# Moving the multiplication that scales h's block scales from VectorE to ScalarE in two quantized feed-forwards

## The chip, the cores and the metric

The kernel runs on one core of a Trainium2 chip. The metric is the device time of one execution in microseconds. The engines named below are TensorE (matrix products), VectorE, ScalarE, GpSimd and SyncE (which here only starts DMAs); in rows of the profile they are PE (PEld for its weight loads), DVE, ACT, POOL and SP.

## What is computed

A macaron block over x of shape 4 x 2048 x 256, float32: half a feed-forward, an attention, half a feed-forward, each behind a layernorm without parameters.

```python
x = x + 0.5 * ffn(layernorm(x), w_gate, w_up, w_down)
x = x + attention(layernorm(x), Wq, Wk, Wv)          # one head of 256, causal
x = x + 0.5 * ffn(layernorm(x), w_gate, w_up, w_down)

def ffn(x, w_gate, w_up, w_down):                    # 256 -> 704 -> 256
    h = silu(fp4_linear(x, w_gate)) * fp4_linear(x, w_up)
    return fp4_linear(h, w_down)

def fp4_linear(x, w):                                # both operands through FP4 and back
    return einsum('bsk,nk->bsn', fp4_quant_dequant(x), fp4_quant_dequant(w))
```

`fp4_quant_dequant` cuts the last dimension into blocks of 16, divides each block by its largest magnitude over 6 (at least 1e-12), rounds to the eight magnitudes 0, 0.5, 1, 1.5, 2, 3, 4, 6 and multiplies by the scale again. So a row of h (704 wide) has 44 block scales.

## The kernel before, in words

**Tiles.** The 8192 rows are 64 tiles of 128 rows, taken in 32 pairs. The first feed-forward makes pairs 0 to 31, then comes the attention, then the second feed-forward makes pairs 32 to 63. Each engine has its own program, with the order written out by hand; they meet only in semaphores.

**One pair of a feed-forward.** TensorE makes the gate and up products of a tile (18 matmuls, line 2023), then the down product of the tile four before it (17 matmuls, line 1980). Behind the gate product ScalarE applies Silu (`act_silu`, line 852); VectorE multiplies it with the up product, which gives h (`dve_h`, 1217), takes the block maxima (`dve_h_amax`, 1221), makes the scales (`dve_h_s`, 1226) and their reciprocals (`dve_h_rin`, 1230). GpSimd divides h by the scales (`pool_h_y`, 648). ScalarE rounds in two steps (`act_h_n`, 859, and `act_h_c`, 865), VectorE finishes the rounding (`dve_h_g`, 1279).

**The scales.** The scales of both tiles of a pair are brought into the range of 16-bit floats by a power of two per row and tile, which `dve_h_max` (1238), `dve_h_pow` (1244) and `dve_h_inv` (1248) find, and which `act_h_fc` (873) gives back to the factor of the result. `dve_h_sp` (1252) multiplies the 2 x 44 scales by the inverse power. The scaled values lie in a tile beside the x scales of a later pair, and three VectorE instructions split both at once into a high and a low half: `dve_h_sd` (1264), `dve_h_sh` (1269), `dve_h_sl` (1274). `dve_h_q` (1287) multiplies codes and halves; SP's queue transposes the product (385 transposes in all), and the down product reads it from there. `dve_res` (1297) adds the down product to x and so frees its bank; there are two banks.

**Beside it.** The same pair carries work for x of later pairs: ScalarE takes its mean, squares, normalised value and rounding (813, 825, 837, 846, 878), GpSimd its reciprocal root and division (609, 617, 623, 637), VectorE its maxima, scales, reciprocals and products (1147, 1160, 1164, 1191, 1206). In the first feed-forward, pairs 8 to 31 also carry layernorm work for the attention: on VectorE the statistics (1441, 1453) and the low half (1479), on ScalarE `act_z` (940) and `act_z_hi` (950), as well as maxima and planes of attention weights (1866, 1878, 1905, 1896) in pairs 19, 20 and 28 to 30.

**Order around the change.** VectorE's order in a pair, from the odd tile's reciprocal on: 1230, 1147 (x of a later pair), 1238, 1217 (h of the next pair's even tile), 1160, 1244, 1279, 1248, **1252**, 1164, **1264**, 1221, 1297, 1269, 1279, 1274, 1226, 1287. ScalarE works on the odd tile of a pair in its program for the next pair: Silu of that pair's even tile (852), the odd tile's first rounding (859), mean of x (813), the odd tile's second step (865), Silu of the odd tile (852), and on.

**Loops.** The first feed-forward is written out pair by pair. In the second, pairs 34 to 49 run in a loop on VectorE and ScalarE, 34 to 59 on GpSimd. From pair 50 on three down products are put off (`SKIPPED`, `LATE`), so that those left over at the end cover the last pairs' chain; the lag between a gate product and its down product grows from four tiles to seven.

Of the kernel before, what the change touches and what calls it, by code (L numbers as in the profile page):

```python
# [5 lines left out]
def macaron_block_kernel(nc, x_in, wq_in, wk_in, wv_in, wg_in, wu_in, wd_in, out):  # L6
# [15 lines left out]
    NP = NT // 2  # L22
    BL = 16
    XB, HB = D // BL, F // BL
# [36 lines left out]
    with ctx:  # L61
# [793 lines left out]
        def act_h_n(n, u):  # L855
            nc.scalar.wait_ge(h_y, n + 1)
            if not isinstance(n, int) or n >= 2:
                nc.scalar.wait_ge(h_c, n - 1)
            nc.scalar.activation(hn[u], hy[u], ACT.Copy, scale=CELLS, bias=-0.5).then_inc(h_n, 1)  # L859
# [7 lines left out]
        def act_h_fc(gp, odd):  # L867
# [4 lines left out]
                nc.scalar.wait_ge(res, 2 * gp - 2)  # L872
            nc.scalar.activation(hfc[fc_buffer(gp, odd)], hpw, ACT.Identity, scale=cst[:, C_D:C_D + 1]).then_inc(h_fc, 1)

        def act_x_c(q):
            nc.scalar.wait_ge(x_n, q + 1)
            nc.scalar.wait_ge(x_q, q)
            nc.scalar.activation(xc, xn, ACT.Copy, scale=0.25 * CODE, bias=0.125 * CODE).then_inc(x_c, 1)

        def act_edge_pair(gp, p, odd, start=None, x2=True, x3=True, x4=True, z1=False, loaded=None):  # L880
            a = 2 * gp
            if loaded is not None:
                nc.scalar.wait_ge(ld_x[2 + odd], loaded)
            if not (isinstance(gp, int) and gp == 0):
                act_silu(a, 0)
            if start != 0:
                act_h_n(a - 1, 1)
            if x4:
                act_x_mean(gp + 4, p + 4, odd)
            if start != 0:  # L890
                act_h_c(a - 1, 1)
            if x4:
                act_x_squares(gp + 4, p + 4, odd)
            act_silu(a + 1, 1)
            if z1:
                act_load_table(ACT.Exp)
            if x2:
                act_x_n(gp + 2)
                act_x_c(gp + 2)
            if x3:  # L900
                act_x_z(gp + 3, p + 3)
            act_h_n(a, 0)
            act_h_c(a, 0)
            if start != 0:
                act_h_fc(gp - 1, 1 - odd)

        def act_pair(gp, p, odd, start=None, x2=True, x3=True, x4=True, z1=False, loaded=None):
            a = 2 * gp
            if not (isinstance(gp, int) and gp == 2):
                act_silu(a, 0)  # L910
            if start != 0:
                act_h_n(a - 1, 1)
            if loaded is not None:
                nc.scalar.wait_ge(ld_x[2 + odd], loaded)
            if x4:
                act_x_mean(gp + 4, p + 4, odd)
            if start != 0:
                act_h_c(a - 1, 1)
            act_silu(a + 1, 1)
            if start != 0:  # L920
                act_h_fc(gp - 1, 1 - odd)
            if z1:
                act_load_table(ACT.Exp)
            if x4:
                act_x_squares(gp + 4, p + 4, odd)
            if x3:
                act_x_z(gp + 3, p + 3)
            if x2:
                act_x_n(gp + 2)
                act_x_c(gp + 2)  # L930
            act_h_n(a, 0)
            act_h_c(a, 0)
# [209 lines left out]

        V = nc.vector

        def dve_x_amax(q):
            V.wait_ge(x_z, q + 1)
            V.tensor_reduce(xam.rearrange("p (t b) -> p t b", t=2), xz.rearrange("p (t b j) -> p t b j", t=2, j=BL),
                            axis=AX.X, op=ALU.max, apply_absolute_value=True).then_inc(x_amax, 1)
# [79 lines left out]
        def dve_h_rin(n, u):  # L1228
            V.wait_ge(h_s, n + 1)
            V.reciprocal(hri[u], hs[u]).then_inc(h_rin, 1)  # L1230

        def of_two(v):

            return v.rearrange("p (u b) -> p u b", u=2)

        def dve_h_max(gp):
            V.wait_ge(h_s, 2 * gp + 2)
# [69 lines left out]
        def dve_edge_pair(gp, qd, p, odd, start=None, x2=True, x3=True, end=False, adds=False):  # L1307

            a = 2 * gp
            if start != 0 or gp != 0:  # L1310
                dve_h_rin(a, 0)
            dve_h(a + 1, 1)
            if start is None:
                dve_res(gp - 2, odd, 0, p * 2 - 4)
            if adds:
                dve_last_add(TB - 2)
            dve_h_amax(a + 1, 1)
            if x2:
                dve_x_g(gp + 2)
            dve_h_s(a + 1, 1)  # L1320
            dve_h_max(gp)
            if start != 0:
                dve_h_q(gp - 1, 1, quad(qd, 2 * odd - 3))
            if x2:
                dve_x_q(gp + 2, 0, (qd + odd, 1 - odd))
                dve_x_q(gp + 2, 1)
            dve_h_pow(gp)
            dve_h_rin(a + 1, 1)
            dve_h_inv(gp)
            if x3:  # L1330
                dve_x_amax(gp + 3)
            dve_h_sp(gp)
            if not end:
                dve_h(a + 2, 0)
            dve_h_g(a, 0)
            if x3:
                dve_x_s(gp + 3)
            dve_h_sd(gp, x3)
            dve_h_sh(gp, x3)
            if x3:  # L1340
                dve_x_rin(gp + 3)
            dve_h_sl(gp, x3)
            if start is None:
                dve_res(gp - 2, odd, 1, p * 2 - 3)
            if adds:
                dve_last_add(TB - 1)
            if not end:
                dve_h_amax(a + 2, 0)
                dve_h_g(a + 1, 1)
                dve_h_s(a + 2, 0)  # L1350
            dve_h_q(gp, 0, quad(qd, 2 * odd - 2))

        def dve_pair(gp, qd, p, odd, start=None, x2=True, x3=True, end=False, adds=False):

            a = 2 * gp
            static = isinstance(gp, int)
            before = [h_transposed(a + t) if static else quad(qd, 2 * odd + t) for t in (-3, -2)]

            def res_part(u):
                if not static:  # L1360
                    dve_res(gp - 2, odd, u, p * 2 - 4 + u)
                elif gp == 2:
                    if u == 0:
                        dve_res_of(1)
                elif down_after(a + u) is not None:
                    dve_res_of(down_after(a + u))

            if start != 0 or gp != 0:
                dve_h_rin(a, 0)
            dve_h(a + 1, 1)  # L1370
            res_part(0)
            if adds:
                dve_last_add(TB - 2)
            dve_h_amax(a + 1, 1)
            dve_h_s(a + 1, 1)
            if start != 0:
                dve_h_q(gp - 1, 1, before[0])
            if x2:
                dve_x_g(gp + 2)
                dve_x_q(gp + 2, 0, (qd + odd, 1 - odd))  # L1380
                dve_x_q(gp + 2, 1)
            dve_h_rin(a + 1, 1)
            if x3:
                dve_x_amax(gp + 3)
            dve_h_max(gp)
            if not end:
                dve_h(a + 2, 0)
            if x3:
                dve_x_s(gp + 3)
            dve_h_pow(gp)  # L1390
            dve_h_g(a, 0)
            dve_h_inv(gp)
            dve_h_sp(gp)
            if x3:
                dve_x_rin(gp + 3)
            dve_h_sd(gp, x3)
            if not end:
                dve_h_amax(a + 2, 0)
            res_part(1)
            if adds:  # L1400
                dve_last_add(TB - 1)
            dve_h_sh(gp, x3)
            if not end:
                dve_h_g(a + 1, 1)
            dve_h_sl(gp, x3)
            if not end:
                dve_h_s(a + 2, 0)
            dve_h_q(gp, 0, before[1])


        def dve_last_pair(gp):

            a = 2 * gp
            dve_h_q(gp - 1, 1, h_transposed(a - 3))
            dve_h_rin(a, 0)
            dve_res_of(down_after(a))
            dve_h(a + 1, 1)
            dve_h_amax(a + 1, 1)
            dve_h_s(a + 1, 1)
            dve_h_rin(a + 1, 1)  # L1420
            dve_h_max(gp)
            for m in range(2):
                dve_res_of(a + 1 - LEFT + m)
            dve_h_pow(gp)
            dve_h_g(a, 0)
            dve_h_inv(gp)
            dve_h_sp(gp)
            dve_h_sd(gp, False)
            dve_h_sh(gp, False)
            dve_h_sl(gp, False)  # L1430
            dve_res_of(a + 3 - LEFT)
            dve_h_q(gp, 0, h_transposed(a - 2))
            dve_h_g(a + 1, 1)
            dve_h_q(gp, 1, h_transposed(a - 1))
            for n in range(a + 4 - LEFT, a + 2):
                dve_res_of(n)
# [797 lines left out]
```

## Time and profile before

| | |
|---|---|
| median of 3 runs | 1184.22 us (1184.2 to 1184.25) |
| the profiled execution | 1184.46 us, span 1182.7 us |
| TensorE busy | 1148.3 us, 97% of the span |
| VectorE busy | 973.3 us, 82% |
| ScalarE busy | 789.7 us, 67% |
| GpSimd busy | 533.8 us, 45% |
| granted TensorE clock | 1.0 throughout |

The first feed-forward ends near 390 us, the attention near 830 to 845 us. The shares are averages over the three stages: in 40 slices of the span VectorE is at 9 tenths or more through nearly all of both feed-forwards and between 4 and 9 in the attention. The span is from the first to the last instruction; the execution's own time is longer by 1.8 us. In a time line a row is: start, length, engine, line, operation, output and input, shape, count, and in brackets the idle time ahead of it with what ended it.

### The profile page before, as it was taken

Reading aid. Unit: us, or ns where it says so; the run is one execution under the profiler, and the core shown is the slowest. Engines: PE = TensorE matmul, PEld = TensorE weight load, DVE = VectorE, ACT = ScalarE, POOL = GpSimd, SP = SyncE. Lnnn points to the kernel's source line nnn. Section 1 sums busy time; section 2 is a strip of 40 time slices with the busy share of each in tenths; the row PEclk is TensorE's granted clock in tenths of the full one; section 3 lists DMA queues with packets and bytes.
Section 4 is the critical chain, followed back from the end, with each engine's and each line's share of the span. In section 5 each row is a group of like instructions: output and inputs, shape, how many; then the busy total and the mean of one; then the engine's idle time right before and its main releaser. Section 6 shows DMA issues by size and latency. Waiting matters only on the chain.

```text
span 1182.7 us, 23593 instructions
## 1 busy us (share of the span) xinstructions
PE 1148.3 (97%) x7703; PEld 750.4 (63%) x7703; DVE 973.3 (82%) x2637; ACT 789.7 (67%) x1547; POOL 533.8 (45%) x534
## 2 busy tenths in 40 slices
PE   3899999999999999999999999999999999999998
PEld 2456666666666666776676667666666666666666
DVE  7999999999999775576548655663899999999996
ACT  6988888888866355445535443765678878888862
POOL 2454444454452245434444444444355545555531
PEclk9999999999999999999999999999999999999999
DMA  7666555655653565656475655656265556557555
GB/s 188 135 115 119 115 114 110 127 119 115 128 101 72 109 117 104 125 100 119 92 122 117 109 101 119 112 101 110 55 107 123 109 108 124 118 110 125 115 110 136
DMA packets 463596, 134.68 MB, mean 114 GB/s; under 512 B 442129, under 2 KB 462737, under 8 KB 463505
## 3 DMA queue, kind: packets, MB, share of 16 engines
q1 hardware_dynamic: 462416, 132.54, 58.4%
q10 hardware_dynamic: 1088, 1.05, 0.3%
q8 instruction: 42, 0.69, 0.2%
q14 instruction: 50, 0.40, 0.1%
HBM read 11.34 MB, written 8.39 MB: 17 GB/s over the span
## 4 chain that ended last, share of the span: by engine, by line
PE 61%; DVE 3%; issue 2%; ACT 1%; DMA 1%; POOL 1%; DVEq 0%; POOLq 0%; ACTq 0%
PE ps L2023 18%; PE ps L2070 13%; PE ps L2058 13%; PE ps L1980 11%; PE ps L2036 3%; PE ps L2043 3%; DMA arena<-arena 1%; DVE arena L1499 1%; POOL arena L683 0%; DVE arena L1486 0%; ACT arena L972 0%; PE ps L1971 0%; ACT arena L964 0%; DVE arena L1468 0%; DVE ps L1497 0%
## 5 line engine op out<-in xcount | busy, mean ns | idle before, releaser
L2023 PE MATMUL ps<-wguT,arena 128*128 128x512 f16 (+1 forms) x2304 | 476.9, 361 | 7.6 <-DVE arena L1217 3.5
L2023 PEld LDWEIGHTS ps<-wguT,arena 128*128 128x128 f16 x2304 | 224.8, 98 | 228.0 <-DMA wguT<-arena 3.9
L648 POOL TENSOR_TENSOR arena<-arena 128x704 f32<-128x704 f32 x128 | 193.4, 1511 | 206.7 <-DVE arena L1230 206.6
L1980 PE MATMUL ps<-wdT,arena 128*128 128x256 f16 x2176 | 257.7, 273 | 4.5 <-DMA arena<-arena 3.1
L1980 PEld LDWEIGHTS ps<-wdT,arena 128*128 128x128 f16 x2176 | 212.2, 98 | 44.1 <-DVE x_sb L1297 4.0
L683 POOL TENSOR_TENSOR arena<-arena 128x128 f16<-128x128 f32 (+7 forms) x64 | 143.9, 2248 | 207.4 <-ACT arena L972 115.5
L981 ACT ACTIVATE arena<-ps,arena,cst 128x128 f16<-128x128 f32 (+7 forms) x64 | 80.5, 1258 | 171.7 <-DVE arena L1504 171.6
L2070 PE MATMUL ps<-arena 128*128 128x256 f16 x1632 | 188.5, 273 | 0.3 <-DVE x_sb L1517 0.3
L2058 PE MATMUL ps<-arena 128*128 128x512 f16 (+3 forms) x960 | 187.1, 347 | 1.1 <-ACT arena L972 1.1
L2070 PEld LDWEIGHTS ps<-arena 128*128 128x128 f16 x1632 | 159.0, 98 | 24.6 <-DVE x_sb L1517 0.4
L859 ACT ACTIVATE arena<-arena 128x704 int16<-128x704 f32 x128 | 100.3, 784 | 83.7 <-POOL arena L648 83.4
L852 ACT ACTIVATE arena<-ps,cst 128x704 f32<-128x704 f32 x128 | 107.4, 839 | 62.9 <-PE ps L2023 57.6
L2058 PEld LDWEIGHTS ps<-arena 128*128 128x128 f16 x960 | 91.0, 98 | 88.4 <-ACT arena L972 2.3
L1217 DVE SCALAR_TENSOR_TENSOR arena<-ps,cst,arena 128x704 f32<-128x704 f32 x128 | 116.9, 913 | 21.3 <-PE ps L2023 7.7
L1499 DVE TENSOR_REDUCE arena<-ps 128x1 f32<-128x512 f32 (+3 forms) x160 | 96.1, 608 | 23.8 <-PE ps L2058 21.6
L1287 DVE TENSOR_TENSOR arena<-arena 128x1408 f16<-128x1408 f16 x128 | 113.8, 890 | 0.7 <-issue 0.3
L1221 DVE TENSOR_REDUCE arena<-arena 128x44 f32<-128x704 f32 x128 | 112.0, 875 | 0.2
L637 POOL TENSOR_TENSOR arena<-arena 128x512 f32<-128x512 f32 x64 | 68.9, 1077 | 94.0 <-DVE arena L1164 94.0
L865 ACT ACTIVATE arena<-arena 128x704 f16<-128x704 int16 x128 | 100.3, 784 | 2.4
L1486 DVE SCALAR_TENSOR_TENSOR arena<-ps,arena 128x512 f16<-128x512 f32 x64 | 43.8, 686 | 60.6 <-ACT arena L964 60.5
L972 ACT ACTIVATE arena<-ps,arena,cst 128x128 f32<-128x128 f32 (+7 forms) x64 | 80.1, 1251 | 9.6 <-POOL arena L683 9.6
L1517 DVE SCALAR_TENSOR_TENSOR x_sb<-ps,arena,x_sb 128x256 f32<-128x256 f32 x64 | 31.0, 484 | 58.5 <-PE ps L2070 56.7
(133 smaller groups left out, 1333.0 us busy)
## 6 DMA issues: line engine op xcount, KB each, us to landing
out_dram<-x_sb SPq DMA_DIRECT2D x32, 256.0 KB, 2.7
x_sb<-in_L_attn_x_dram SPq DMA_DIRECT2D x30, 256.0 KB, 3.4
arena<-arena SPq DMA_TRANSPOSE x385, 3.5
arena<-arena SPq DMA_DIRECT2D x8, 256.0 KB, 2.6
arena<-arena SPq DMA_DIRECT2D x4, 512.0 KB, 3.0
arena<-in_L_ffn_w_down_dram SPq DMA_DIRECT2D x1, 704.0 KB, 7.3
arena<-in_L_ffn_w_up_dram SPq DMA_DIRECT2D x1, 640.0 KB, 6.1
x_sb<-in_L_attn_x_dram ACTq DMA_DIRECT2D x2, 256.0 KB, 6.3
```

The lines of the kernel that those rows point to most:

```text
L648: g.tensor_tensor(hy[u].rearrange("p (j b) -> p b j", j=BL), h[u].rearrange("p (b j) -> p b j", j=BL), hri[u].unsqueeze(2).to_broadcast([P ...
L683: nc.gpsimd.tensor_tensor(pq[k][1][:, 0:w], prob[:, 0:w], pq[k][0][:, 0:w], ALU.subtract).then_inc(p_lo, 1)
L852: nc.scalar.activation(sg[u], ps_gate[u], ACT.Silu, scale=cst[:, C_G:C_G + 1]).then_inc(h_silu, 1)
L859: nc.scalar.activation(hn[u], hy[u], ACT.Copy, scale=CELLS, bias=-0.5).then_inc(h_n, 1)
L1217: V.scalar_tensor_tensor(h[u], ps_up[u], cst[:, C_U:C_U + 1], sg[u], ALU.mult, ALU.mult).then_inc(h_h, 1)
L1221: V.tensor_reduce(ham[u], h[u].rearrange("p (b j) -> p b j", j=BL), axis=AX.X, op=ALU.max, apply_absolute_value=True).then_inc(h_amax, 1)
L1287: V.tensor_tensor(hq[u].rearrange("p (l j b) -> p l j b", l=2, j=BL), hc[u].rearrange("p (j b) -> p j b", j=BL).unsqueeze(1).to_broadcast( ...
L1499: m = V.tensor_reduce(scmax[:, c:c + 1], ps_s[:, c0 + c * GW:c0 + end], axis=AX.X, op=ALU.max)
L1980: i = nc.tensor.matmul(ps_dn[w % 2], hT[w][:, c * P:(c + 1) * P], wdT[:, k:k + FT + 2:FT + 1, :], start=(s == 0), stop=(s == len(DOWN_STEP ...
L2023: i = nc.tensor.matmul(psf[:, 1536 * u + lo:1536 * u + hi], xv[:, u, xl, kt, :], wguT[:, wl, lo // P:hi // P, kt, :], start=(s == 0), stop ...
L2058: m = nc.tensor.matmul(ps_s[:, c0:c0 + w], y[:, k, yl, qc:qc + P], zT[:, k, zl, k0:k0 + w], start=(s == 0), stop=(s == KT * 3 - 1))
L2070: m = nc.tensor.matmul(ps_o[out_bank(b, i)], pT[color(i)][pl][:, k, :], vs[:, vt, vl, :], start=(s == 0), stop=(s == len(steps) - 1))
```

## The change

`dve_h_sp` is left out for all pairs but 0, 1, 31 and 63. In its place ScalarE makes two activations, one per tile, of 128 x 44 values each, with the inverse power as a scale per row. They stand in ScalarE's program for the next pair, directly behind the odd tile's first rounding, wait for the inverse power (`h_in`), and the second raises the semaphore `h_sp` for which `dve_h_sd` waits. Nothing else in VectorE's order changes; `of_two` only moves up in the file.

```diff
+        def scales_on_act(gp):
+            return not isinstance(gp, int) or 2 <= gp % NP < NP - 1 or gp in (NP, NP + 1)
+
+        def act_h_sp(gp):
+            if scales_on_act(gp):
+                nc.scalar.wait_ge(h_in, gp + 1)
+                for u in range(2):
+                    i = nc.scalar.activation(hsp[:, u * HB:(u + 1) * HB], hs[u], ACT.Identity, scale=hin[:, u:u + 1])
+                i.then_inc(h_sp, 1)
...
@@ act_edge_pair and act_pair
             if start != 0:
                 act_h_n(a - 1, 1)
+                act_h_sp(gp - 1)
...
@@ dve_edge_pair, dve_pair and dve_last_pair
-            dve_h_sp(gp)
+            if not scales_on_act(gp):
+                dve_h_sp(gp)
```

## Rows read from the trace of the kernel before

**Rows 1.** Costliest groups of the page: busy, mean, idle time before.
```profile
L1980 PE MATMUL ps<-wdT,arena 128*128 128x256 f16 x2176 | 257.7, 273 | 4.5 <-DMA arena<-arena 3.1
```
**Rows 2.** Busy time by stretch: length, PE, PEld, DVE, ACT, POOL, clock, DMA.
```profile
190.00:250.00 60.00, 59.75 (x388) 37.56 (x386) 59.41 (x162) 47.36 (x102) 28.68 (x34) 1.00 0.65 126
860.00:1020.00 160.00, 160.00 (x1039) 101.44 (x1038) 157.07 (x401) 129.57 (x312) 83.49 (x89) 1.00 0.58 115
```
**Rows 3.** Time line of TensorE, two down products of pair 15.
```profile
204.78 2.02 PE L1980 MATMUL ps<-wdT,arena 128*128 128x256 f16 x17
...
210.19 2.02 PE L1980 MATMUL ps<-wdT,arena 128*128 128x256 f16 x17
```
**Rows 4.** Time line of VectorE in pair 15, and the next pair's split.
```profile
204.67 0.42 DVE L1230 RECIPROCAL arena<-arena 128x44 f32<-128x44 f32 x1
...
206.97 0.16 DVE L1248 TENSOR_SCALAR arena<-arena 128x2 int32<-128x2 int32 x1
207.16 0.25 DVE L1252 TENSOR_TENSOR arena<-arena 128x88 f32<-128x88 f32 x1
...
207.59 0.22 DVE L1264 SCALAR_TENSOR_TENSOR arena<-arena 128x120 f32<-128x120 f32 x1
...
208.52 0.47 DVE L1297 SCALAR_TENSOR_TENSOR x_sb<-ps,arena,x_sb 128x256 f32<-128x256 f32 x1
...
218.37 0.22 DVE L1264 SCALAR_TENSOR_TENSOR arena<-arena 128x120 f32<-128x120 f32 x1
```
**Rows 5.** Time lines of GpSimd and ScalarE around the same place.
```profile
205.17 1.52 POOL L648 TENSOR_TENSOR arena<-arena 128x704 f32<-128x704 f32 x1 [1.98 <-DVE arena L1230]
...
206.72 0.79 ACT L859 ACTIVATE arena<-arena 128x704 int16<-128x704 f32 x1 [1.73 <-POOL arena L648]
207.42 0.40 ACT L813 ACTIVATE arena<-x_sb 128x256 bf16<-128x256 f32 x1
...
209.42 0.85 ACT L852 ACTIVATE arena<-ps,cst 128x704 f32<-128x704 f32 x1 [0.43 <-PE ps L2023]
210.17 0.28 ACT L873 ACTIVATE arena<-arena,cst 128x2 f32<-128x2 f32 x1
...
211.34 1.08 ACT L837 ACTIVATE arena<-x_sb,arena 128x256 f32<-128x256 f32 x2
```
**Rows 6.** One line's instructions: lengths in ns (least, median, most).
```profile
L1264 DVE SCALAR_TENSOR_TENSOR arena<-arena x64: 218/220/284, 45.9 to 1169.2; 128x120 f32<-128x120 f32 x58, 128x88 f32<-128x88 f32 x6
```
**Rows 7.** Time lines: VectorE standing in pairs 12 and 21, TensorE behind them.
```profile
172.80 0.95 DVE L1217 SCALAR_TENSOR_TENSOR arena<-ps,cst,arena 128x704 f32<-128x704 f32 x1 [1.16 <-issue]
...
188.09 2.03 PE L1980 MATMUL ps<-wdT,arena 128*128 128x256 f16 x17 [0.15 <-DVE x_sb L1297]
...
272.76 0.95 DVE L1217 SCALAR_TENSOR_TENSOR arena<-ps,cst,arena 128x704 f32<-128x704 f32 x1 [1.43 <-issue]
```
**Rows 8.** Time line of GpSimd and VectorE in the second feed-forward's loop.
```profile
943.19 1.52 POOL L648 TENSOR_TENSOR arena<-arena 128x704 f32<-128x704 f32 x1
...
943.97 0.78 DVE L1226 TENSOR_SCALAR arena<-arena 128x44 f32<-128x44 f32 x1
```
**Rows 9.** Time lines of VectorE (pairs 50, 51) and TensorE behind the loop.
```profile
1035.21 0.22 DVE L1264 SCALAR_TENSOR_TENSOR arena<-arena 128x120 f32<-128x120 f32 x1
...
1036.14 0.47 DVE L1297 SCALAR_TENSOR_TENSOR x_sb<-ps,arena,x_sb 128x256 f32<-128x256 f32 x1
...
1037.32 2.02 PE L1980 MATMUL ps<-wdT,arena 128*128 128x256 f16 x17
...
1045.40 0.22 DVE L1264 SCALAR_TENSOR_TENSOR arena<-arena 128x120 f32<-128x120 f32 x1
...
1120.34 2.02 PE L1980 MATMUL ps<-wdT,arena 128*128 128x256 f16 x17
```
**Rows 10.** Time lines at the end of the first feed-forward.
```profile
369.55 0.95 DVE L1217 SCALAR_TENSOR_TENSOR arena<-ps,cst,arena 128x704 f32<-128x704 f32 x1 [0.62 <-issue]
...
377.90 2.02 PE L1980 MATMUL ps<-wdT,arena 128*128 128x256 f16 x17 [0.88 <-DMA arena<-arena]
```

More of the change, by code:

```diff
@@ L912, in act_pair @@
                 act_h_n(a - 1, 1)
+                act_h_sp(gp - 1)
             if loaded is not None:
@@ L1143, in macaron_block_kernel, with of_two @@
         V = nc.vector
+        def of_two(v):
+            return v.rearrange("p (u b) -> p u b", u=2)
         def dve_x_amax(q):
@@ L1230, in dve_h_rin @@
             V.reciprocal(hri[u], hs[u]).then_inc(h_rin, 1)
-        def of_two(v):
-            return v.rearrange("p (u b) -> p u b", u=2)
         def dve_h_max(gp):
@@ L1392, in dve_pair @@
             dve_h_inv(gp)
-            dve_h_sp(gp)
+            if not scales_on_act(gp):
+                dve_h_sp(gp)
             if x3:
@@ L1426, in dve_last_pair @@
             dve_h_inv(gp)
-            dve_h_sp(gp)
+            if not scales_on_act(gp):
+                dve_h_sp(gp)
             dve_h_sd(gp, False)
```

## The prediction

> **What bounds the kernel now.** I read the page first, for the share of each engine by slice, then the busy times of stretches inside the two feed-forwards, then the time lines of TensorE, VectorE, ScalarE and GpSimd for single pairs, and last the places where VectorE or TensorE stood. A pair is two tiles of 128 rows.
>
> TensorE sets the time. In the steady part of the second feed-forward it is busy for the whole of 160 us [rows 2], and in all it stands only 4.5 us before matmuls of the down product [rows 1]. Its starts of successive down products are 5.41 us apart [rows 3], so a pair takes it 10.83. VectorE has hardly any room: in the same 160 us it is busy for 157.07. In pair 15 of the first feed-forward its scale splits (line 1264) start at 207.59 and at 218.37 [rows 4], 10.78 apart, with its instructions back to back; without the side jobs of the attention's layernorm a pair takes 10.19 (the splits of pairs 50 and 51 in [rows 9]). TensorE stays in front only as long as VectorE needs no more than 10.83 per pair, or lives on its lead. That lead is about one microsecond: the addition that frees a bank of the down product ends at 208.99 (208.52 plus 0.47), and the matmul that needs that bank starts at 210.19 [rows 3, 4]. At 188.09 it is used up and TensorE waits 0.15 for the addition [rows 7].
>
> **What the change removes.** One VectorE multiplication per pair, 0.25 long, which holds the engine from 207.16 until the next instruction, at most 0.25 [rows 4]. It goes from 60 of the 64 pairs (2 to 30 and 32 to 62).
>
> **What it adds.** Two ScalarE activations of 128x44 with a scale from a column. No row has that size. The nearest are an activation of the same kind with 2 columns, 0.28, and two of 256 columns, 1.08 together [rows 5]. An activation starts about 0.09 before the end of the one ahead (207.42 against 207.51), so one of 256 columns is 0.585 long. A straight line gives 0.33 for 44 columns and 0.57 for the two. The ends are 0.47 (both as short as 2 columns) and 1.08; 44 lies far nearer to 2, so I take 0.57. The Trainium skill, page "ScalarE: Activation LUTs", section "What ACT_TABLE_LOAD costs", states 186 ns, 0.833 ns per element and 93 ns for each pointer operand, which would give an estimated 0.32 for one and 0.54 for the two; the rows at 2 and 256 columns agree with it, and the sum would be some 0.5 us smaller by it.
>
> ScalarE can pay: it waits 1.73 for GpSimd and 0.43 for TensorE in this pair [rows 5], and needs 0.45 to 0.5 more. Behind the new activations stand the mean of a later pair, the odd h's second step and a Silu; the scale's own wait holds none of them up, because the inverse power (line 1248) ends at 207.13, before the odd rounding (line 859) ends at 207.51 [rows 4, 5].
>
> **What it moves.** This is the point. The multiplication was in VectorE's own order; now VectorE's next step, the split at line 1264, must wait for ScalarE, and there the scale stands behind the odd rounding. That follows GpSimd's division (205.17 to 206.69), which follows VectorE's reciprocal (204.67 plus 0.42) [rows 4, 5]. So it is a chain of fixed length from VectorE's own reciprocal, and running later does not shorten it. The rounding ends at 207.51; the next activation began 0.09 before that end; two take 0.57, to 207.99; with about 0.08 for the signal (from GpSimd to ScalarE it was 0.03 here) the split starts at 208.07 instead of 207.59, 0.48 late. A split that starts after a wait is also longer, up to 284 ns against 220 [rows 6]. I take 0.50 lost by VectorE per pair, instead of 0.2 gained; the ends are 0.38 and 1.05. Everything behind the split moves: the next maximum, the addition (line 1297), both other split steps and the multiplication whose result SP's queue transposes for the down product. SP waits longer, its order is unchanged.
>
> **Where 0.50 per pair becomes time.** VectorE would need 10.69 in a plain pair and 11.28 in one with a side job, against TensorE's 10.83. I add up the lag of VectorE behind the old schedule.
>
> First feed-forward. Pairs 2 to 11 collect more than the lead, but in pairs 12 and 13 VectorE stood 1.16 for a late Silu [rows 7], held up by the layernorm work put into ScalarE, and there the lag is mostly taken back. I carry 0.6. Pairs 14 to 19 have no idle time to give (VectorE is busy 59.41 of the 60 us from 190 to 250 [rows 2]): six times 0.50, to 3.6. Pairs 20 and 21 have (1.43 in one place [rows 7]), but the ScalarE work that causes it is fed by the same late VectorE, so I take back 0.5 only: 3.1. Pairs 22 to 27: six times 0.50, 6.1. Pair 28 adds 0.35, 29 gives back 0.15, 30 adds 0.55: 6.8. At the end VectorE leads the chain (TensorE waits 0.88 for a transposed tile at 377.90 [rows 10]), VectorE's 0.62 there is a wait for a Silu on the same chain, and pair 31 keeps its multiplication. About **6.7 us** reach the attention, which the change does not touch.
>
> Second feed-forward. Pairs 32 and 33 wait for TensorE anyway: nothing. In the loop (34 to 49) VectorE's instruction for 44 block scales at 943.97 takes 0.78, though one for 88 takes 0.25 [rows 4], and it ends when GpSimd's division does, at 944.71 [rows 8]. That division waits for a step of ScalarE that follows TensorE's gate product, so it doesn't move: arriving 0.5 later there costs VectorE nothing. This cover hides 16 pairs; without it they would cost 0.50 less the 0.64 of room in 10.19, still nothing at first. Behind the loop, down products are put off and TensorE asks for more: from the one at 1037.32 to the one at 1120.34 are 83.02 us in which VectorE makes eight pairs [rows 9]. At 10.69, less 0.4 each for two additions that fall away, these need 84.7: 1.7 more. The lead at the first is 0.71 (addition to 1036.61) against a lag of 1.05, 0.34 more. Together 2.0; in the last pairs VectorE has room and gives back 0.1: **1.9 us**.
>
> Sum: 6.7 + 1.9 = 8.6 us. The profiled execution took 1184.46 us, with a span of 1182.7; it becomes 1193.1 (span 1191.3), and since it lies 0.24 above the median of 1184.22, I forecast **1192.8 us**. By the ends of 0.38 and 1.05 per pair the same sum gives about 5.5 and, as the loop is then bound too, up to 28 us.
>
> **Rivals.**
>
> *Much worse* (chance 0.08, above 1199). The activations cost nearer 0.5 each, VectorE's loss passes 0.65, and the loop of the second feed-forward becomes VectorE's as well: 16 pairs more. Against it: the 2-column row at 0.28.
>
> *Nearly nothing* (0.08, within 2.4 us either way; another 0.07 for a loss of up to 3 us). The lag stays inside the lead, as in the loop of rows 8, and TensorE never waits. Against it: 10.78 per pair with no idle time around pair 15 [rows 2, 4], and a lead near 1 us, which two or three pairs use up.
>
> *Faster* (0.05, about 1182). ScalarE's scale is ready before VectorE arrives. VectorE then gains some 0.2 per pair, and of TensorE's 4.5 us before down products some 2 go. The Trainium skill, page "Perfetto Trace Analysis", section "Optimizing Scalar/DVE Operations", says that offloading to ScalarE may make sense where VectorE is saturated; by that rule the time falls to this. It decides from the point where the odd rounding ends some 0.6 before the inverse power; here it ends 0.38 after it [rows 4, 5]. Only pairs with a late Silu, such as 12, have it the other way round.
>
> *The forecast*, a loss of 0.4 to 0.65 per pair that reaches TensorE in parts of both feed-forwards (0.72): 1187 to 1199.
>
> **How the numbers follow.** 0.2% is 2.4 us, about what a measurement of this kernel can tell from no change. Faster by more: 0.05; within: 0.08; slower: 0.87 (0.72 + 0.08 + 0.07). The range is the forecast's own with 1 us of the smaller losses below it, 1186.0 to 1199.0.
>
> **What would show it.** Line 1264 starting 0.5 to 0.6 behind the end of the odd rounding in every changed pair, and VectorE idle before it for 0.6 or so, released by the new activation. Two activations of about 0.32 on ScalarE. TensorE waiting at line 1980 for line 1297 or for transposes in pairs 16 to 19, 22 to 31 and behind pair 50, and not in the loop from 860 to 1020. The start of the attention about 6.7 later, the end 8.6. I am wrong if the activations are much longer or shorter, if the side jobs leave VectorE more room than its back-to-back rows say, or if the loop loses its cover.

## The result: 31 us slower, and the profile after

The changed kernel takes **1215.25 us** (median of 4 runs, 1214.88 to 1215.73) against 1184.21 for the kernel before: a ratio of 1.0263, 95% interval 1.0245 to 1.0280. The forecast was 1192.8, the range 1186 to 1199. The sign was right and the size was not: 31 us lost where 8.6 were forecast. The profiled execution took 1214.91 us, with a span of 1213.1.

In the rows of the changed kernel the line numbers have moved: the split is line 1277 (before 1264), the addition 1310 (1297), h's scales 1243 (1226), the down product 1996 (1980); the two new activations are line 883. GpSimd's lines and ScalarE's up to 865 kept their numbers. In some of the experiments lines lie a few further down again.

The page's row of the down product, and the waits of VectorE and TensorE (total, times, longest):

```profile
L1996 PE MATMUL ps<-wdT,arena 128*128 128x256 f16 x2176 | 259.8, 274 | 26.2 <-DVE x_sb L1310 19.5
```
```profile
DVE arena L1277 <- ACT arena L883: 36.6, 59, 1.0
```
```profile
PE ps L1996 <- DVE x_sb L1310: 19.5, 25, 2.3
...
PE ps L1996 <- DMA arena<-arena: 5.2, 8, 1.7
```

TensorE now stands 26.2 us before down products, not 4.5 [rows 1], and most of that for VectorE's addition. VectorE waits 59 times for the new activations, 0.62 on average. Now the same pair 15 as in [rows 4, 5], first VectorE with the next pair's split, then GpSimd and ScalarE:

```profile
210.88 0.42 DVE L1247 RECIPROCAL arena<-arena 128x44 f32<-128x44 f32 x1
...
213.16 0.17 DVE L1261 TENSOR_SCALAR arena<-arena 128x2 int32<-128x2 int32 x1
213.23 0.35 DVE L1181 RECIPROCAL arena<-arena 128x32 f32<-128x32 f32 x1
214.18 0.68 DVE L1277 SCALAR_TENSOR_TENSOR arena<-arena 128x120 f32<-128x120 f32 x1 [0.60 <-ACT arena L883]
214.78 0.87 DVE L1238 TENSOR_REDUCE arena<-arena 128x44 f32<-128x704 f32 x1
215.58 0.47 DVE L1310 SCALAR_TENSOR_TENSOR x_sb<-ps,arena,x_sb 128x256 f32<-128x256 f32 x1
...
225.80 0.69 DVE L1277 SCALAR_TENSOR_TENSOR arena<-arena 128x120 f32<-128x120 f32 x1 [0.59 <-ACT arena L883]
```
```profile
211.38 1.50 POOL L648 TENSOR_TENSOR arena<-arena 128x704 f32<-128x704 f32 x1 [1.98 <-DVE arena L1247]
213.66 1.07 POOL L637 TENSOR_TENSOR arena<-arena 128x512 f32<-128x512 f32 x1 [0.78 <-DVE arena L1181]
```
```profile
212.91 0.79 ACT L859 ACTIVATE arena<-arena 128x704 int16<-128x704 f32 x1 [1.96 <-POOL arena L648]
213.61 0.54 ACT L883 ACTIVATE arena<-arena 128x44 f32<-128x44 f32 x2
```

The chain is the one forecast: reciprocal, GpSimd's division of h (in the code GpSimd multiplies by the reciprocal), odd rounding, two activations of 0.54 together, split. Counted from the end of the inverse power (line 1261), the split starts 0.85 later; before it was 0.46. So the wait costs **0.39**. But then the split lasts 0.68, not 0.22, and ends at 214.86, just behind GpSimd's division for x (213.66 + 1.07 = 214.73). That division is released by VectorE's own reciprocal at line 1181. On GpSimd's time line of the kernel before it reads:

```profile
207.75 1.08 POOL L637 TENSOR_TENSOR arena<-arena 128x512 f32<-128x512 f32 x1 [1.06 <-DVE arena L1164]
```

There the split started at 207.59 [rows 4] and this division at 207.75, so the split was first; now the division is first, and VectorE is held until it has ended. That is another **0.46**, and a pair costs VectorE **0.85**: the two splits shown are 11.62 apart, against 10.78 in [rows 4].

The Trainium skill, page "SBUF — State Buffer", section "Who interferes with whom", says that a VectorE instruction with two inputs in SBUF contends with a GpSimd instruction that reads SBUF, and that whoever issues first holds what they share for the whole instruction while the other fully blocks. The trace agrees: in all 54 pairs of the changed kernel in which the two meet, the split starts 0.28 to 0.61 behind the division and ends 0.11 to 0.14 behind it.

Where it adds up: the start of `dve_h` for the odd tile (line 1234) in pairs 31, 34, 50 and 63, on VectorE's time line, first in the changed kernel and then in the kernel before (line 1217).

```profile
394.30 0.85 DVE L1234 SCALAR_TENSOR_TENSOR arena<-ps,cst,arena 128x704 f32<-128x704 f32 x1
...
872.68 0.95 DVE L1234 SCALAR_TENSOR_TENSOR arena<-ps,cst,arena 128x704 f32<-128x704 f32 x1 [0.27 <-PE ps L2039]
...
1052.36 0.85 DVE L1234 SCALAR_TENSOR_TENSOR arena<-ps,cst,arena 128x704 f32<-128x704 f32 x1
...
1194.97 0.94 DVE L1234 SCALAR_TENSOR_TENSOR arena<-ps,cst,arena 128x704 f32<-128x704 f32 x1
```

```profile
376.24 0.85 DVE L1217 SCALAR_TENSOR_TENSOR arena<-ps,cst,arena 128x704 f32<-128x704 f32 x1
...
855.07 0.95 DVE L1217 SCALAR_TENSOR_TENSOR arena<-ps,cst,arena 128x704 f32<-128x704 f32 x1 [0.23 <-PE ps L2023]
...
1028.57 0.85 DVE L1217 SCALAR_TENSOR_TENSOR arena<-ps,cst,arena 128x704 f32<-128x704 f32 x1
...
1164.50 0.94 DVE L1217 SCALAR_TENSOR_TENSOR arena<-ps,cst,arena 128x704 f32<-128x704 f32 x1
```

The lag is thus 18.1 us at the end of the first feed-forward, 17.6 where the loop of the second begins, 23.8 behind the loop and 30.5 at the end: **18.1** from the first feed-forward, **6.2** from the loop, **6.7** from the pairs behind it; the attention between gives back 0.5.

In the loop, VectorE's time line shows the scales of an even tile and the split, and GpSimd's the division for x:

```profile
953.65 0.19 DVE L1243 TENSOR_SCALAR arena<-arena 128x44 f32<-128x44 f32 x1
...
959.07 0.59 DVE L1277 SCALAR_TENSOR_TENSOR arena<-arena 128x120 f32<-128x120 f32 x1 [0.68 <-ACT arena L883]
```
```profile
958.47 1.07 POOL L637 TENSOR_TENSOR arena<-arena 128x512 f32<-128x512 f32 x1 [0.77 <-DVE arena L1181]
```

The hold at line 1226 of 0.78 in [rows 8], which was to absorb the wait, is gone (0.19), as the sum assumed. But a loss of up to 0.85 is more than the 0.64 of room that was counted there (10.83 less 10.19). The splits of pairs 34 and 49 start at 880.75 and 1048.62, 11.19 per pair; 10.19 and 0.85 would be 11.04, so the room in the loop was also some 0.15 smaller than counted. TensorE waits here too (time line of TensorE, in pair 16, in the loop and behind it):

```profile
227.73 2.03 PE L1996 MATMUL ps<-wdT,arena 128*128 128x256 f16 x17 [0.62 <-DVE x_sb L1310]
...
972.33 2.03 PE L1996 MATMUL ps<-wdT,arena 128*128 128x256 f16 x17 [0.40 <-DVE x_sb L1310]
...
1061.39 2.86 PE L1996 MATMUL ps<-wdT,arena 128*128 128x256 f16 x13 [1.99 <-DVE x_sb L1310]
```

### The profile page after: what moved, and what is told of

The parts are those of the page before. It is cut to its first block and busy times, and to the rows that moved or that the text cites. A ratio compares the mean times of both kernels' runs of the same rounds, so it can differ in the third digit from the quotient of the medians.

```text
span 1213.1 us, 23653 instructions
## 1 busy us (share of the span) xinstructions
PE 1157.7 (95%) x7703; PEld 747.5 (62%) x7703; DVE 975.0 (80%) x2577; ACT 814.6 (67%) x1667; POOL 524.6 (43%) x534
## 3 DMA queue, kind: packets, MB, share of 16 engines
q10 hardware_dynamic: 1088, 1.05, 0.3%
## 5 line engine op out<-in xcount | busy, mean ns | idle before, releaser
L1996 PE MATMUL ps<-wdT,arena 128*128 128x256 f16 x2176 | 259.8, 274 | 26.2 <-DVE x_sb L1310 19.5
L1996 PEld LDWEIGHTS ps<-wdT,arena 128*128 128x128 f16 x2176 | 209.1, 98 | 78.1 <-DVE x_sb L1310 41.7
L1515 DVE TENSOR_REDUCE arena<-ps 128x1 f32<-128x512 f32 (+3 forms) x160 | 96.1, 608 | 23.8 <-PE ps L2074 21.6
```

Source lines behind the costliest of these rows:

```text
L1996: i = nc.tensor.matmul(ps_dn[w % 2], hT[w][:, c * P:(c + 1) * P], wdT[:, k:k + FT + 2:FT + 1, :], start=(s == 0), stop=(s == len(DOWN_STEP ...
```

## Experiments

Three explanations stood against each other at first. **A**: per pair, 0.39 of waiting and 0.46 of collision with GpSimd's division. **B**: the ScalarE work behind the new activations, all of it 0.45 us later. **C**: the wait alone, with the long split a symptom.

### The split later in VectorE's order

```diff
-            dve_h_sd(gp, x3)
             if not end:
                 dve_h_amax(a + 2, 0)
             res_part(1)
...
+            dve_h_sd(gp, x3)
             dve_h_sh(gp, x3)
```

> The changed kernel with VectorE's scale split (h_sd) moved behind the next maximum and the addition, 1.2 us later in VectorE's order. Theory A (the split loses 0.39 us waiting for ScalarE and another 0.46 us because it then runs into GpSimd's 1.07 us division for x): both vanish, the split lasts 0.22 us, VectorE is some 0.2 us per pair ahead of the kernel before, and the time is 1181 to 1184.5 us. Theory B (what costs is the ScalarE work behind the new activations, which all comes 0.45 us later): more than 1195 us. Theory C (the wait alone costs it all, the long split does not matter): as A.

Measured: 1187.45 us, ratio 1.0023 (1.0013 to 1.0032). 28 of the 31 us are back, so B is not the bulk of it; 3 us are left, which A (1181 to 1184.5) had not. A and C expected the same here, and are told apart further down. VectorE's time line in pair 15, and its waits:

```profile
209.35 0.27 DVE L1277 SCALAR_TENSOR_TENSOR arena<-arena 128x120 f32<-128x120 f32 x1
209.66 0.28 DVE L1282 SCALAR_TENSOR_TENSOR arena<-arena 128x120 f16<-128x120 f32 x1
210.38 0.34 DVE L1292 TENSOR_SCALAR arena<-arena 128x704 int16<-128x704 int16 x1 [0.44 <-ACT arena L865]
```
```profile
DVE arena L1292 <- ACT arena L865: 20.7, 50, 0.5
```

The split waits for nothing and is not held. Now VectorE waits 0.44 two instructions later, for the odd tile's second step on ScalarE (`act_h_c`, line 865), which stands behind the new activations and two means for x. In the changed kernel this wait could not be seen, since VectorE was late there anyway.

### GpSimd's division ahead of the split

```diff
             if x3:
                 dve_x_s(gp + 3)
+                dve_x_rin(gp + 3)
             dve_h_pow(gp)
...
-            if x3:
-                dve_x_rin(gp + 3)
             dve_h_sd(gp, x3)
```

> The changed kernel with VectorE's reciprocal for x (x_rin) some 0.4 us earlier, ahead of the power of two, so that GpSimd's division for x, which it releases, is over when the scales arrive from ScalarE. The wait for ScalarE stays as it is. Theory A: the split lasts 0.22 us instead of 0.67, VectorE loses 0.39 us per pair as the prediction had it, and the time is 1188 to 1194 us. Theory B: no change, 1213 to 1217. Theory C: still above 1205.

Measured: 1242.83 us, ratio 1.0482 (1.0464 to 1.0499). It got worse by another 28 us. A (1188 to 1194) and B (no change) missed; C's "above 1205" holds, though the wait, 0.62, is hardly longer than before. VectorE and GpSimd in pair 15:

```profile
210.19 1.03 DVE L1261 TENSOR_SCALAR arena<-arena 128x2 int32<-128x2 int32 x1
211.84 0.28 DVE L1277 SCALAR_TENSOR_TENSOR arena<-arena 128x120 f32<-128x120 f32 x1 [0.62 <-ACT arena L883]
```
```profile
210.09 1.10 POOL L637 TENSOR_TENSOR arena<-arena 128x512 f32<-128x512 f32 x1 [0.52 <-DVE arena L1181]
```

The division now starts 0.10 ahead of the inverse power, not 0.50 behind it (213.66 against 213.16 in the changed kernel), and holds this instruction instead: 128x2 values, 1.03 us in place of 0.17. The new activations wait for that inverse, and the split for them: both costs in a row. The collision was moved, not removed. A's mechanism holds; its expectation overlooked which instruction came next.

### The collision alone, with nothing on ScalarE

```diff
+            if x3:
+                dve_x_rin(gp + 3)
             dve_h_sp(gp)
-            if x3:
-                dve_x_rin(gp + 3)
             dve_h_sd(gp, x3)
```

> The kernel before, ScalarE untouched, with VectorE's reciprocal for x one place earlier, ahead of the scale product (h_sp), so that the product or the split runs into GpSimd's division for x. Theory A: product and split together last about 0.8 us longer per pair, with no wait for ScalarE, and the time is 1203 to 1216 us. Theories B and C: within 2 us of 1184.2.

Measured: 1204.28 us, ratio 1.0165 (1.0148 to 1.0182), as A expected; B and C (within 2 us of 1184.2) missed. VectorE and GpSimd in pair 15:

```profile
213.29 0.35 DVE L1164 RECIPROCAL arena<-arena 128x32 f32<-128x32 f32 x1
213.56 0.19 DVE L1252 TENSOR_TENSOR arena<-arena 128x88 f32<-128x88 f32 x1
213.78 1.14 DVE L1264 SCALAR_TENSOR_TENSOR arena<-arena 128x120 f32<-128x120 f32 x1
```
```profile
213.73 1.07 POOL L637 TENSOR_TENSOR arena<-arena 128x512 f32<-128x512 f32 x1 [0.77 <-DVE arena L1164]
```

Two instructions change places on VectorE, 0.2 us apart. The split starts 0.05 behind the division, not 0.16 ahead of it, and lasts 1.14. In the first feed-forward that is 0.85 per pair, and its end comes 17.8 us later (`dve_h` of pair 31 at 394.01), nearly the changed kernel's 18.1. In the second, from pair 34 to 59 only every other pair was held (splits of 1.14 and 0.28 in turn), and the rest of the loss is small. In the pairs that were not held, the split starts 0.02 to 0.03 ahead of the division, and now the division is the longer one, 1.21 in place of 1.07 (pair 34):

```profile
880.48 0.28 DVE L1264 SCALAR_TENSOR_TENSOR arena<-arena 128x120 f32<-128x120 f32 x1
```
```profile
880.50 1.21 POOL L637 TENSOR_TENSOR arena<-arena 128x512 f32<-128x512 f32 x1 [0.89 <-DVE arena L1164]
```

### ScalarE's extra work alone

```diff
+        def act_extra():
+            for u in range(2):
+                i = nc.scalar.activation(sg[1][:, u * HB:(u + 1) * HB], id32[:, u * HB:(u + 1) * HB], ACT.Identity,
+                                         scale=cst[:, C_D:C_D + 1])
...
                 act_h_n(a - 1, 1)
+                act_extra()
```

> The kernel before, VectorE untouched, with two activations of 128x44 added on ScalarE behind every odd rounding; their result is used by nobody. Theory A: ScalarE takes 0.45 us more of its idle time and the time stays within 1.5 us of 1184.2. Theory B: above 1195 us.

Measured: 1189.17 us, ratio 1.0037 (1.0023 to 1.0051): 4.7 us, between A's 1.5 and B's 11. Added activations on ScalarE, and VectorE's wait behind them:

```profile
208.20 0.54 ACT L879 ACTIVATE arena<-id,cst 128x44 f32<-128x44 f32 x2
```
```profile
210.25 0.34 DVE L1291 TENSOR_SCALAR arena<-arena 128x704 int16<-128x704 int16 x1 [0.28 <-ACT arena L866]
```

So ScalarE's idle 1.73 in [rows 5] did not make the work free: it lies ahead of the odd rounding, and what stands behind the rounding is delayed in full. This is the same wait as in split_later.

### Both orders: the split later, and the second step ahead of the means

On top of split_later:

```diff
             if start != 0:
                 act_h_n(a - 1, 1)
                 act_h_sp(gp - 1)
+            if start != 0:
+                act_h_c(a - 1, 1)
             if loaded is not None:
                 nc.scalar.wait_ge(ld_x[2 + odd], loaded)
             if x4:
                 act_x_mean(gp + 4, p + 4, odd)
-            if start != 0:
-                act_h_c(a - 1, 1)
             act_silu(a + 1, 1)
```

> split_later, and on ScalarE the odd h's second step (h_c) ahead of the two means for x, so that VectorE no longer waits for it at h_g (20.7 us of waiting in split_later). Theory S (what is left of the loss is this wait): it vanishes, VectorE needs some 10.6 us per pair with a side job, TensorE waits less than in the kernel before, and the time is 1181.5 to 1184.3 us. Rival P (what is left comes from Silus that ScalarE starts late in pairs 12, 13, 20, 21 and 28, where it has the attention's layernorm work too): 1185.5 to 1188.

Measured: **1182.14 us**, ratio 0.9979 (0.9970 to 0.9988): faster than both kernels, as theory S expected. The page's row of the down product, ScalarE and VectorE in pair 15:

```profile
L1996 PE MATMUL ps<-wdT,arena 128*128 128x256 f16 x2176 | 257.3, 273 | 1.3 <-DMA arena<-arena 1.2
```
```profile
207.18 0.54 ACT L883 ACTIVATE arena<-arena 128x44 f32<-128x44 f32 x2
207.62 0.78 ACT L865 ACTIVATE arena<-arena 128x704 f16<-128x704 int16 x1
```
```profile
208.19 0.27 DVE L1277 SCALAR_TENSOR_TENSOR arena<-arena 128x120 f32<-128x120 f32 x1
208.50 0.28 DVE L1282 SCALAR_TENSOR_TENSOR arena<-arena 128x120 f16<-128x120 f32 x1
208.70 0.34 DVE L1292 TENSOR_SCALAR arena<-arena 128x704 int16<-128x704 int16 x1
```

The three VectorE instructions follow each other without a wait. A pair with a side job takes VectorE 10.61 (before 10.78), and TensorE's 4.5 us before down products have become 1.3. The time is that of the prediction's rival *Faster* (about 1182), reached only when VectorE meets neither the scale nor the second step too early.

### The same two orders without the change

The two edits of split_later and codes_ahead, on the kernel before:

```diff
-            dve_h_sd(gp, x3)
             if not end:
                 dve_h_amax(a + 2, 0)
...
+            dve_h_sd(gp, x3)
             dve_h_sh(gp, x3)
...
+            if start != 0:
+                act_h_c(a - 1, 1)
             if loaded is not None:
...
-            if start != 0:
-                act_h_c(a - 1, 1)
             act_silu(a + 1, 1)
```

> The kernel before, its scale product left on VectorE, with both orders of codes_ahead (split behind the addition, second step ahead of the means). If a gain of codes_ahead comes from the product on ScalarE, this one stays within 1 us of 1184.2; if it comes from the orders, this one has it too: below 1183.

Measured: 1186.30 us, ratio 1.0014 (1.0005 to 1.0023): no gain but a small loss, outside the 1 us that was expected. The gain of codes_ahead therefore needs the product on ScalarE; the orders alone do not give it. A pair takes VectorE 10.91 here: with the split right ahead of the step that reads it, the split lasts 0.27 and the next waits for its result.

### A known loss on VectorE alone

```diff
             V.wait_ge(h_in, gp + 1)
+            for k in range(2):
+                ...
+                V.tensor_tensor(of_two(jsd[:, 0:2 * HB]), of_two(hs2), hin.unsqueeze(2).to_broadcast([P, 2, HB]), ALU.mult
+                                ).then_inc(h_extra, 1)
             V.tensor_tensor(of_two(hsp), of_two(hs2), hin.unsqueeze(2).to_broadcast([P, 2, HB]), ALU.mult
```

> The kernel before with the scale product done three times on VectorE, each behind the last: ScalarE and GpSimd's collision untouched, VectorE some 0.4 to 0.5 us longer in every pair. This is the loss that the prediction worked with. If its way from a loss per pair to the time was right: 7 to 9 us more, 1190.5 to 1193.5. If that step was too small too: above 1196.

Measured: 1197.39 us, ratio 1.0109 (1.0093 to 1.0124), so 13 us for 0.45 us per pair (10.78 becomes 11.23 around pair 15). That is above 1196, the second expectation: the prediction's way from a loss per pair to the time was too small as well. Pairs 0, 1, 31 and 63, which the change leaves alone, are lengthened too. Of the trace's 12.6, 8.6 arise in the first feed-forward and 2.2 in the second. In the stretch 376 to 400 the granted clock was 0.93 in place of 1.00. VectorE's time line with the two added products, and the busy times of that stretch, the clock third from the right:

```profile
209.32 0.53 DVE L1256 TENSOR_TENSOR arena<-arena 128x88 f32<-128x88 f32 x2
```
```profile
376.00:400.00 24.00, 21.59 (x157) 15.72 (x155) 19.71 (x47) 10.70 (x17) 4.49 (x3) 0.93 0.51 84
```

24 us at 0.93 are up to 1.7 us; this part belongs to neither expectation, but the execution with a mean granted clock of 1.000 still took 1196.61. With four added products:

```diff
-            for k in range(2):
+            for k in range(4):
```

> The kernel before with the scale product done five times on VectorE: some 0.9 us longer per pair, ScalarE untouched and no collision. If a loss of VectorE per pair sets the time whatever causes it, this comes to about the changed kernel's time with its 0.85 us: 1210 to 1222. If ScalarE's extra work carries a part of the changed kernel's loss: below 1207.

Measured: 1235.38 us, ratio 1.0429 (1.0411 to 1.0446), above what was expected. The loss was 1.01 per pair, not 0.9; pairs 0, 1, 31 and 63 are lengthened here too; the stretch 376 to 400 ran at 0.93 again; and one split in the loop (pair 37) ran into GpSimd's division and lasted 0.98. It says that a loss on VectorE alone can cost all of the changed kernel's time and more. As a ruler for 0.85 it is too coarse.

### The wait alone, without the collision

```diff
             pool_h_y(2 * gp + 1, 1)
             if x3:
+                nc.gpsimd.wait_ge(h_sd, gp + 1)
                 pool_x_y(gp + 3)
```

> The changed kernel with GpSimd's division for x made to wait for VectorE's split (some 0.8 us later), every engine's order as it was: the wait for ScalarE stays, the collision goes. Theory A: the split lasts 0.22 to 0.28 us, VectorE loses 0.39 to 0.45 us per pair, and since 0.45 us per pair cost 13 us in before_product_3x, the time is 1192 to 1198 us. If the division only holds another VectorE instruction instead: above 1205.

Measured: **1194.55 us**, ratio 1.0084 (1.0068 to 1.0101), as A expected. VectorE and GpSimd in pair 15:

```profile
212.31 0.28 DVE L1278 SCALAR_TENSOR_TENSOR arena<-arena 128x120 f32<-128x120 f32 x1 [0.60 <-ACT arena L884]
```
```profile
212.68 1.08 POOL L637 TENSOR_TENSOR arena<-arena 128x512 f32<-128x512 f32 x1 [1.66 <-DVE arena L1278]
```

One wait on GpSimd, ahead of a division that is in no hurry, gives back 20.7 of the 31 us. What falls into the division now is a reduction and the addition, and they last what they always did (0.88 and 0.48). The wait is as long as in the changed kernel, so C, by which it costs all, is refuted. This is the kernel that the prediction computed: the wait of 0.60, a split 0.06 longer, 0.45 per pair, and 10 us.

### The activations ahead of the odd rounding

```diff
             if start != 0:
-                act_h_n(a - 1, 1)
                 act_h_sp(gp - 1)
+                act_h_n(a - 1, 1)
```

> The changed kernel with the two new activations ahead of the odd rounding instead of behind it: they are done some 0.25 us earlier and the rounding some 0.7 us later. Theory A (the split ends with GpSimd's division anyway): the split starts earlier, lasts that much longer, ends no earlier, and the later second step costs something more: 1214 to 1222 us. If the length of the wait were what counts: 1203 to 1210.

Measured: 1216.38 us, ratio 1.0271 (1.0256 to 1.0287), as A expected. VectorE and GpSimd:

```profile
215.19 0.91 DVE L1277 SCALAR_TENSOR_TENSOR arena<-arena 128x120 f32<-128x120 f32 x1 [0.37 <-ACT arena L883]
```
```profile
214.90 1.08 POOL L637 TENSOR_TENSOR arena<-arena 128x512 f32<-128x512 f32 x1 [0.78 <-DVE arena L1181]
```

The wait is 0.23 shorter and the split 0.23 longer: a shorter wait is worth nothing while the division still comes first. This speaks against C.

### Only the second step earlier

The changed kernel with one of codes_ahead's edits:

```diff
+            if start != 0:
+                act_h_c(a - 1, 1)
             if loaded is not None:
                 nc.scalar.wait_ge(ld_x[2 + odd], loaded)
             if x4:
                 act_x_mean(gp + 4, p + 4, odd)
-            if start != 0:
-                act_h_c(a - 1, 1)
             act_silu(a + 1, 1)
```

> The changed kernel with only the second of codes_ahead's two orders (the odd h's second step ahead of the means on ScalarE), the split left where it was. Theory A: wait and collision stay, and VectorE comes too late anyway to wait for the second step: 1212 to 1217. If the second step's delay were a part of the changed kernel's loss by itself: below 1210.

Measured: 1215.80 us, ratio 1.0263 (1.0246 to 1.0280), no change, as A expected. The second step on ScalarE matters only once VectorE is no longer late.

## Why the prediction missed

- **What bounds the kernel.** TensorE, with VectorE close behind: held. A loss on VectorE reaches TensorE through the addition (19.5 us of its waits).
- **The price of the activations.** 0.32 each and 0.54 together, against 0.57 from the straight line. The estimate from the Trainium skill, page "ScalarE: Activation LUTs", section "What ACT_TABLE_LOAD costs", was 0.54, and the trace agrees with it.
- **When the split starts.** Forecast 0.48 later, measured 0.39. The chain behind VectorE's own reciprocal was read rightly: from it to the split are 3.29 to 3.40 in 55 of the 60 changed pairs, however late VectorE is.
- **The step that failed: "I take 0.50 lost by VectorE per pair".** It gave a split that starts after a wait 0.06 more, from the longest split in [rows 6], and measured 0.45 to 0.46 more, because the delay carried it past the start of GpSimd's division. The same hold stands in [rows 8], and GpSimd's time line before has the division starting 0.16 behind the split; the prediction moved the split by 0.48 without asking what GpSimd starts within that time. Without the collision the loss is 0.45 and the time 1194.55, inside the range (division_waits).
- **From a loss per pair to the time.** 8.6 us were forecast for 0.50; by the prediction's own two sums (5.5 at 0.38, 8.6 at 0.50) 0.45 would give 7.3. The trace of division_waits has 10.0 for 0.45: 7.6 us in the first feed-forward and 2.4 in the second (its first pair starts 2.7 late, at a granted clock of 0.83 from 20 to 40, which is taken off). So this step was small by some 2.7 us, which alone would have left the time inside the range. For the upper end, 1.05, the prediction gave up to 28 us; 0.85 cost 31. The terms for pairs 28 to 30 and the lag of 1.05 behind the loop rest on no row that is shown. The lags at pair 20 and 28 were forecast as 3.6 and 6.1 and measured there as 3.6 and 6.4.
- **The cover in the loop.** "This cover hides 16 pairs" holds at 0.45: in division_waits TensorE doesn't wait at the down products around 940 to 1010. At 0.85 it does not: a pair takes VectorE 11.19 against TensorE's 10.83, and 6.2 us are lost. The rival *Much worse* named the point (a loss over 0.65 makes the loop VectorE's as well), but with dearer activations as its cause. Its time came true, its mechanism did not, and 0.08 was too little.
- **ScalarE can pay.** Only in part. The extra work alone cost 4.7 us, since it stands behind the rounding and ahead of the second step that VectorE needs. The prediction named that step as standing behind the activations and did not follow who waits for it.
- **The signs.** The split 0.48 behind the rounding's end, VectorE idle for 0.62, activations of 0.32, waits in pairs 16 to 19 and 22 to 31: seen. No waits in the loop, and the attention 6.7 us later: not seen (waits up to 0.41; 18.1).

## What to carry to other kernels

When an instruction is delayed, ask what it now runs beside, not only what it waits for: on VectorE and GpSimd an order of 0.2 us decided over some 0.46 us in each of 54 pairs. Moving a step to another engine turns a neighbour in one queue into a chain across two; place its reader far enough behind, and see that nothing else that is needed soon queues behind the moved work. Here that turned 31 us lost into 2 us gained with the same two activations.

## What the runs showed of the hardware

- A VectorE instruction of 128x2 int32, 0.17 us long, took 1.03 beside GpSimd's instruction of 128x512 (division_earlier); one of 128x120 float32, 0.22 long in the kernel before, took 0.59 to 1.14. The hold goes by when the other engine's instruction ends, not by the size of the one held, and it appears as busy time, not as a wait.
- Beside the same GpSimd instruction a reduction of 128x704 (0.83 to 0.88) and the addition, which reads PSUM, (0.47 to 0.48) were not held.
- It goes both ways: in the loop of the kernel before, GpSimd's power of 128x2 values started at 933.70, 0.01 behind a VectorE multiplication of 0.88 (933.69), and took 1.42; in the changed kernel, starting first (at 953.20), it took 0.71. The division that started 0.02 behind the split took 1.21 in place of 1.07 (before_division_first).
